# The first MoE's router split into two halves of the tokens

## The edit

The router works on one half of the tokens at a time, with a semaphore count for each half. The first half's gates are stored ahead of the experts; the second half is turned by TensorE behind the first experts' first matmuls, and stored by the sync queue behind the third spread. The logits of the halves go to two banks, and the turned gates to banks 4 to 7 and from there to `hnT` rather than `h_gated`. The first four experts' weights are asked for ahead of the gates' store: in the first pass also ahead of the fills, in the second as soon as the normalised tokens begin.

```diff
@@ router0_vector (each operation on [:, ts] in place of all tiles)
-        def router0_vector(c, stage):
-            c.link(nc.vector.memset(pick0[:, :, E8:W0], SENTINEL))
-            c.eng.wait_ge(M0["logits"], stage + 1)
...
+        def router0_vector(c, H):
+            half = H % HALVES
+            ts = slice(half * HALF_TILES, (half + 1) * HALF_TILES)
...
+            c.eng.wait_ge(M0["logits"], H + 1)
+            nc.vector.tensor_copy(logit0[:, ts, :], bank[2 + half][:, 0:HALF_TILES * E8].rearrange("p (j e) -> p j e", e=E8))\
+                .then_inc(M0["logit"], 1)
...
@@ router0_scalar
+            act.wait_ge(M0["logit"], H + 1)
+            nc.scalar.activation(gate0[:, ts, :], logit0[:, ts, :], ACT.Sigmoid).then_inc(M0["sigmoid"], 1)
+            act.wait_ge(M0["picked"], H + 1)
+            nc.scalar.activation(root0[:, ts, :], gate0[:, ts, :], ACT.Sqrt).then_inc(M0["rooted"], 1)
+            act.wait_ge(M0["hnlower"], (H // HALVES + 1) * QUADS)
+            for k in range(HQ):
+                act.wait_ge(M0["wT"], H * HQ + k + 1)
+                q = half * HQ + k
+                nc.scalar.activation(hnT[0:E8, q * COLS:(q + 1) * COLS], bank[4 + k][0:E8, :], ACT.Copy)\
+                    .then_inc(M0["wTcopy"], 1)
...
@@ router0_sync
-            for q in range(QUADS):
-                sp.wait_ge(M0["wTcopy"], stage * QUADS + q + 1)
+            for k in range(HQ):
+                q = (H % HALVES) * HQ + k
+                sp.wait_ge(M0["wTcopy"], H * HQ + k + 1)
                 sp.dma_start(roots[q * pieces:(q + 1) * pieces, 0:E8, :].rearrange("c e t -> e c t"),
-                             h_gated[0:E8, q % 4, :].rearrange("e (c t) -> e c t", t=PIECE))\
-                    .then_inc(M0[f"stored{q % 4}"], 16)
+                             hnT[0:E8, q * COLS:(q + 1) * COLS].rearrange("e (c t) -> e c t", t=PIECE))\
+                    .then_inc(M0[f"stored{k}"], 16)
             for u in range(4):
-                sp.wait_ge(M0[f"stored{u}"], 16 * (stage + 1) * QUADS // 4)
+                sp.wait_ge(M0[f"stored{u}"], 16 * (H + 1))
...
@@ experts0_sync
+        def load_weights0(sp, N, e):
+            after(sp, M0["wlower"], N - SLOTS + 1)
+            sp.dma_start(raw[:, N % SLOTS, :], a["moe0_experts"][e]).then_inc(M0[f"load{N % SLOTS}"], 16)
+
+        def load_first_weights0(sp, n):
+            for N, e in experts_of(n)[:SLOTS]:
+                load_weights0(sp, N, e)
...
-                after(sp, M0["wlower"], N - SLOTS + 1)
-                sp.dma_start(raw[:, N % SLOTS, :], a["moe0_experts"][e]).then_inc(M0[f"load{N % SLOTS}"], 16)
+                if n % HALVES or e >= SLOTS:
+                    load_weights0(sp, N, e)
...
+                if n % HALVES == 0 and e == SPREADS - 1:
+                    router0_sync(sp, n + 1)
@@ experts0_tensor
+                if k < HQ and n % HALVES == 0:
+                    pe.wait_ge(M0["wTcopy"], (n + 1) * HQ + quad + 1)
...
+            if n % HALVES == 0:
+                router0_tensor(pe, n + 1)
@@ sync stream
+            load_first_weights0(sp, 0)
             sp.wait_ge(s_fill, 1)
             for k in range(FIRST_FILLS):
                 fill_slots(sp, k * FIRST_FILL, FIRST_FILL)
...
-            router0_sync(sp, 1)
+            sp.wait_ge(M0["xn"], QUADS + 1)
+            load_first_weights0(sp, 2)
+            router0_sync(sp, 2)
@@ tensor stream (second pass; the first calls it with 0 as before)
-            router0_tensor(pe, 1)
+            router0_tensor(pe, 2)
@@ scalar stream
             router0_scalar(act, 0)
-            experts0_scalar(act, 0, False, True)
+            weights_upper0(act, E9 * 0)
+            router0_scalar(act, 1)
+            experts0_scalar(act, 0, True, True)
...
-            router0_scalar(act, 1)
-            experts0_scalar(act, 2, False, False)
+            router0_scalar(act, 2)
+            weights_upper0(act, E9 * 2)
+            router0_scalar(act, 3)
+            experts0_scalar(act, 2, True, False)
@@ vector stream
             router0_vector(c, 0)
+            router0_vector(c, 1)
...
-            router0_vector(c, 1)
+            router0_vector(c, 2)
+            router0_vector(c, 3)
```

More of the change, by code:

```diff
@@ L394, in ln0_tensor @@
                     for t in range((q - 1) * QUAD, q * QUAD):
-                        last = nc.tensor.matmul(bank[2][:, t * E8:(t + 1) * E8], hnT[:, t * P:(t + 1) * P], moe0_router[:],
-                                                start=True, stop=True)
-            last.then_inc(M0["logits"], 1)
+                        at = (t % HALF_TILES) * E8
+                        last = nc.tensor.matmul(bank[2 + t // HALF_TILES][:, at:at + E8], hnT[:, t * P:(t + 1) * P],
+                                                moe0_router[:], start=True, stop=True)
+                    if q % HQ == 0:
+                        last.then_inc(M0["logits"], 1)
         def ln0_scalar(act, stage):
@@ L411, in ln0_gpsimd @@
                     .then_inc(M0["hnlower"], 1)
-        def router0_vector(c, stage):
-            c.link(nc.vector.memset(pick0[:, :, E8:W0], SENTINEL))
-            c.eng.wait_ge(M0["logits"], stage + 1)
[L416 to L420, removed]
+        def router0_vector(c, H):
+            half = H % HALVES
+            ts = slice(half * HALF_TILES, (half + 1) * HALF_TILES)
+            tiles = range(half * HALF_TILES, (half + 1) * HALF_TILES)
+            c.link(nc.vector.memset(pick0[:, ts, E8:W0], SENTINEL))
+            c.eng.wait_ge(M0["logits"], H + 1)
+            nc.vector.tensor_copy(logit0[:, ts, :], bank[2 + half][:, 0:HALF_TILES * E8].rearrange("p (j e) -> p j e", e=E8))\
+                .then_inc(M0["logit"], 1)
+            c.eng.wait_ge(M0["logit"], H + 1)
+            bias = moe0_bias[:].unsqueeze(1).broadcast_to([P, HALF_TILES, E8])
+            c.link(nc.vector.tensor_tensor(pick0[:, ts, 0:E8], logit0[:, ts, :], bias, ALU.add))
+            for t in tiles:
@@ L421, in router0_vector @@
                 c.add(nc.vector.max(top8[:, t, :], pick0[:, t, 0:E8]))
             c.wait()
-            c.link(nc.vector.memset(top8[:, :, MOE0.top:8], SENTINEL))
-            for t in range(TILES):
+            c.link(nc.vector.memset(top8[:, ts, MOE0.top:8], SENTINEL))
+            for t in tiles:
                 c.add(nc.vector.match_replace(pick0[:, t, :], top8[:, t, :], pick0[:, t, :], PICKED))
             c.wait()
-            c.eng.wait_ge(M0["sigmoid"], stage + 1)
-            c.link(nc.vector.scalar_tensor_tensor(gate0[:], pick0[:, :, 0:E8], PICKED, gate0[:], ALU.is_equal, ALU.mult))
@@ L429, in router0_vector @@
[L429 to L432, removed]
-                .then_inc(M0["picked"], 1)
-            c.eng.wait_ge(M0["rooted"], stage + 1)
-            c.eng.wait_ge(M0["picked"], stage + 1)
@@ L437, in router0_vector @@
[L437 to L441, removed]
-                .then_inc(M0["weights"], 1)
[L444 to L448, removed]
-            for q in range(QUADS):
[L450 to L461, removed]
+            c.eng.wait_ge(M0["sigmoid"], H + 1)
+            g, r, l = gate0[:, ts, :], root0[:, ts, :], logit0[:, ts, :]
+            c.link(nc.vector.scalar_tensor_tensor(g, pick0[:, ts, 0:E8], PICKED, g, ALU.is_equal, ALU.mult))
+            c.link(nc.vector.tensor_reduce(wsum[:, ts], g, AX, ALU.add))
@@ new lines, in router0_vector @@
+            c.link(nc.vector.tensor_scalar(wsum[:, ts], wsum[:, ts], MOE0.eps, 1.0 / MOE0.scale, ALU.add, ALU.mult))
+            c.link(nc.vector.reciprocal(wrec[:, ts], wsum[:, ts]))
+            nc.vector.tensor_tensor(g, g, wrec[:, ts].unsqueeze(2).broadcast_to([P, HALF_TILES, E8]), ALU.mult)\
+                .then_inc(M0["picked"], 1)
+            c.eng.wait_ge(M0["rooted"], H + 1)
+            c.eng.wait_ge(M0["picked"], H + 1)
+            c.link(nc.vector.tensor_scalar(l, r, TINY, None, ALU.max))
@@ new lines, in router0_vector, with router0_scalar @@
+            c.link(nc.vector.reciprocal(l, l))
+            c.link(nc.vector.tensor_tensor(l, l, g, ALU.mult))
+            c.link(nc.vector.tensor_tensor(l, l, r, ALU.add))
+            nc.vector.scalar_tensor_tensor(g, pick0[:, ts, 0:E8], PICKED, l, ALU.is_equal, ALU.mult)\
+                .then_inc(M0["weights"], 1)
+        def router0_scalar(act, H):
+            half = H % HALVES
+            ts = slice(half * HALF_TILES, (half + 1) * HALF_TILES)
+            act.wait_ge(M0["logit"], H + 1)
[8 more added lines that the diff above has]
+                    .then_inc(M0["wTcopy"], 1)
@@ L462, in router0_tensor @@
+        def router0_tensor(pe, H):
+            half = H % HALVES
+            pe.wait_ge(M0["weights"], H + 1)
+            for k in range(HQ):
+                if half:
+                    pe.wait_ge(M0["wTcopy"], (H - 1) * HQ + k + 1)
                 for j in range(QUAD):
-                    last = nc.tensor.transpose(wT_bank(q)[0:E8, j * P:(j + 1) * P], gate0[:, q * QUAD + j, :], ident[:])
```

(21 more changed lines are left out.)

## The program it belongs to

```python
logits = jnp.einsum('btd,ed->bte', x, gate_w)
_, idx = jax.lax.top_k(logits + lb_bias, K)               # K = 2 of 8
w = jax.nn.sigmoid(jnp.take_along_axis(logits, idx, axis=-1))
w = w / (jnp.sum(w, axis=-1, keepdims=True) + 1e-06)
...
hidden = jnp.square(jax.nn.relu(jnp.einsum('nd,ehd->neh', xf, w1)))
expert_out = jnp.einsum('neh,edh->ned', hidden, w2)
moe_out = jnp.einsum('ned,ne->nd', expert_out, we)
...
return moe_out + shared
...
x = x + 0.5 * _L0_ffn_ref(_layernorm(x), ...)
x = x + _L0_attn_ref(_layernorm(x), ...)
x = x + 0.5 * _L0_ffn_ref(_layernorm(x), ...)
```

## Where the time went without the edit

| what | value |
|---|---|
| time, median of three | 2489.69 us |
| the profiled execution: time, span | 2487.82 us, 2485.8 us |
| busy: PE, DVE, ACT, POOL | 65%, 62%, 35%, 45% |
| first pass: router's gates start, first expert's multiply | 47.19 us, 81.11 us |
| second pass: the same | 760.62 us, 792.45 us |
| `spread<-roots`, 32 issues of 1 MB, median from issue to landing | 8.6 us |
| `slots_in<-fill`, the six issues of 3 MB, median | 26.6 us |

### Profiler output for the unedited kernel

The page is one execution under the profiler, slowest core; times in us unless marked ns, Lnnn a source line. Parts: engine busy times, 40 slices in busy tenths (PEclk is TensorE's granted clock), DMA queues, the critical chain, the costliest instruction groups (busy, mean ns, idle before and its releaser), DMA issues.

```text
span 2485.8 us, 42729 instructions
## 1 busy us (share of the span) xinstructions
PE 1617.4 (65%) x12518; PEld 1311.2 (53%) x12518; DVE 1544.5 (62%) x5426; ACT 870.2 (35%) x1805; POOL 1130.4 (45%) x1159
## 2 busy tenths in 40 slices
PE   3886888888886874457767757750675776777100
PEld 3564777777775653346656645540454665666100
DVE  5464444445454779747767766773796677677333
ACT  2673455455434644112221217720682221212000
POOL 1341000000002337777646634417774773765576
PEclk9897899999986987678887868875898888878555
DMA  9854977777703622479989855401444997998321
GB/s 339 213 131 80 142 130 128 132 127 129 128 26 86 130 76 95 133 235 321 303 256 298 275 164 109 89 12 52 136 121 131 306 318 263 306 281 259 98 60 56
DMA packets 363822, 414.73 MB, mean 167 GB/s; under 512 B 49668, under 2 KB 298440, under 8 KB 363592
## 3 DMA queue, kind: packets, MB, share of 16 engines
q1 hardware_dynamic: 281576, 323.85, 49.5%
q0 software_dynamic: 32768, 67.17, 9.1%
q10 hardware_dynamic: 49248, 20.99, 3.4%
HBM read 237.49 MB, written 174.33 MB: 166 GB/s over the span
## 4 chain that ended last, share of the span: by engine, by line
PE 38%; DVE 23%; POOL 12%; issue 12%; ACT 5%; DMA 5%; SPq 3%; DVEq 2%; ACTq 1%; POOLq 0%
POOL yr L1061 6%; POOL slots_in L1049 5%; PE bank L924 5%; PE bank L912 5%; DVE x L998 4%; PE bank L1113 4%; PE bank L936 4%; DVE junk L788 2%; PE bank L1148 2%; PE bank L1141 2%; PE bank L1121 2%; DVE yg L1035 2%; DVE score L1018 2%; DVE score L1302 2%; DVEq L850 1%
## 5 line engine op out<-in xcount | busy, mean ns | idle before, releaser
L1061 POOL DMA_INDIRECT yr<-slots_out,row x512 | 485.1, 948 | 397.2 <-issue 146.4
L1049 POOL DMA_INDIRECT slots_in<-xn_all,into x512 | 499.3, 975 | 247.5 <-issue 175.0
L912 PE MATMUL bank<-ident,xg 128*128 128x128 f32 x1152 | 198.7, 329 | 229.1 <-DVE half_T L1011 142.5
L912 PEld LDWEIGHTS bank<-ident,xg 128*128 128x128 f32 x1152 | 157.6, 168 | 252.7 <-issue 212.2
L1302 DVE SCALAR_TENSOR_TENSOR score<-score,causal 128x384 f32<-128x384 f32 x256 | 140.7, 590 | 237.9 <-ACT score L1204 237.8
L998 DVE SCALAR_TENSOR_TENSOR x<-yr,gate,x 128x128 f32<-128x128 f32 x512 | 180.2, 352 | 161.6 <-DMA yr<-slots_out,row 145.8
L1035 DVE COPY yg<-bank 128x512 f32<-128x512 f32 x288 | 184.3, 682 | 153.6 <-PE bank L936 137.7
L959 ACT ACTIVATE half_T<-bank 128x512 f32<-128x512 f32 x144 | 86.0, 597 | 547.1 <-PE bank L912 365.8
L1292 POOL TENSOR_TENSOR qk_parts<-qk_rest,qk_parts 128x512 bf16<-128x512 f32 x32 | 36.3, 1156 | 428.6 <-ACT qk_parts L1234 428.6
L1113 PE MATMUL bank<-v,score 128*128 128x65 f32 x1536 | 205.7, 286 | 14.9 <-DVE y_tok L1320 9.3
L1113 PEld LDWEIGHTS bank<-v,score 128*128 128x128 f32 x1536 | 194.1, 203 | 23.9 <-DVE score L1302 10.9
(11 more groups left out here) (191 smaller groups left out, 3144.4 us busy)
## 6 DMA issues: line engine op xcount, KB each, us to landing
xg<-slots_in SPq DMA_DIRECT2D x144, 512.0 KB
slots_out<-yg SPq DMA_DIRECT2D x144, 512.0 KB
spread<-roots SPq DMA_DIRECT2D x32, 1024.0 KB, 8.6
slots_in<-fill SPq DMA_DIRECT2D x16, 1536.0 KB, 5.4
slots_in<-fill SPq DMA_DIRECT2D x6, 3072.0 KB, 26.6
wd<-in_moe_experts ACTq DMA_DIRECT2D x576, 32.0 KB
wd<-in_moe_experts SPq DMA_DIRECT2D x576, 32.0 KB
bounce<-qk_parts SPq DMA_DIRECT2D x32, 384.0 KB, 3.0
```

The lines of the kernel that those rows point to most:

```text
L912: last = nc.tensor.transpose(bank[j // QUAD][:, (j % QUAD) * P:(j % QUAD + 1) * P], xg[:, G % 4, j * D:(j + 1) * D], ident[:])
L1049: nc.gpsimd.indirect_dma_start(slots_in, bass.IndirectOffsetOnAxis(into8[:, half, at:at + 1], 0), xn_all[:, own_tiles(r) + t, :], None).th ...
L1061: nc.gpsimd.indirect_dma_start(yr[:, R % 3, k, :], None, slots_out[half], bass.IndirectOffsetOnAxis(row8[:, half, at:at + 1], 0))\
```

## Forecast, written ahead of the run

The prediction took each pass's serial wait for gates and their spread as the bound: 2489.7 - 12.5 (second pass) + 1 (first pass) = 2478 us, range 2471 to 2485; faster by over 0.2% had chance 0.88.

## Timing with the edit

Faster: a run takes 0.72% less time than it did.

The changed kernel took 2463.87 us (median of five runs, 2462.41 to 2473.30) against 2487.78 us before (five runs, 2485.11 to 2492.45). The ratio of the runs is 0.9928 with a 95% interval from 0.9902 to 0.9953, which is 18 us less, between 12 and 24.

The account below looks back on a forecast made before the run.

Parts of the forecast that it names:

- the chain passes on what it gets: Behind each router pass: the chain is serial, so time gained or lost in a pass reaches the total, 2478 us.
- The second pass's gain of 14 us at the first spread: Second pass's router: with halves, gates stored by 770, first spread asked for 14 us earlier, landing near 778.
- 5.5 us for each queued spread: Second pass's sync queue: at 189 GB/s a spread takes 5.5 us, so the third lands near 789, the store near 790.
- a fourth spread that comes late: Fourth spread near 798 in the second pass, gaining 12.5 us, not 14; near 99 in the first, plus 1 us.
- The sync queue's wait for the store: Second half's store queues behind 3 MB; strongest contrary case: fourth and fifth experts starve some 8 us per pass, 2492 us.
- The first pass held back by the fills: First pass: fills hold the DMA engines until about 68 us, the early store sits behind; first spread gains some 2 us.
- the weights in front would push the fills back 1 to 2 us: First pass's queue: the first experts' weights, put ahead of the fills, push them back 1 to 2 us.
- The weights asked for early: Both passes: the first weights asked for early save nothing of their own, since the spread lands after them.

## Review

### Why the forecast missed

**The main cause of the result** is the second pass's router. (Each pass runs the router over all tokens and then eight experts and a shared one.) With the tokens in halves the first spread, the broadcast by which the experts' hidden layer is multiplied, is asked for 31.3 us behind the pass's first normalised tile in place of 45.1. Those 14 us reach the steady beat of the experts undiminished: the sixth spread's request, just ahead of the fourth expert's first multiply, comes 14.1 us earlier by the trace, and with the change in the second pass alone the kernel saved 17 us (11 to 23) of the 18 (12 to 24) that the whole change saved. The first pass adds 2.6 us in the trace; alone it saved 4 us (-1 to 8). What follows the second pass took 1675.7 us, before 1675.3: the chain passes on what it gets, as the forecast said.

**The second pass's gain of 14 us at the first spread: right.** The forecast put the table load where ScalarE's drain ends, the gates at 10 us less and the spread 14 us earlier; 13.8 was measured. It comes from two things. When the first half's ranking was held until all logits were there, the request came at 35.9 us: 4.6 us are overlap with the logits, and 9.2 are left for having half the work in front of the spread (0.4 of them for the weights, which no longer stand there). The Trainium skill, "ScalarE: Activation LUTs", section "What ACT_TABLE_LOAD costs", gives about 1283 ns for a load, and a drain of about 1380 ns with it. The trace has 1.28 us for the load, and the activation starts 1.30 us after the load does (748.55 to 749.85), straight behind the instruction in front of it; no drain shows, so the measurement decides.

**The step that failed: 5.5 us for each queued spread, and so a fourth spread that comes late.** The forecast let the second half's store land 20 us behind the first spread's request, once the third spread had landed, with the fourth spread held up behind it. For this it took the 189 GB/s of a window of the kernel before that ends with the first spread's landing. Measured were 15.9 us (760.13 to 776.06). The second and the third spread landed 4.7 and 3.5 us behind the one before them, not 5.5, and the store 1.2 us ahead of the third spread (775.90 and 777.06), not 1 behind it. The number of queued spreads doesn't explain this: in the kernel before, too, all three were asked for by 789.8, within the window of 787.0 to 792.4 that gave the 189. The rate is some 150 to 190 GB/s until the first landing and some 300 behind it (302 from 792.40 to 799.00 in the kernel before, 261 to 328 in windows of 2 us after); why it rises there these runs don't show. The fourth spread landed at 784.63, 2.6 us ahead of its first use at 787.21, and the fourth expert waits 0.75 us for ScalarE and not for it. In the first pass it landed at 93.86, ahead of its use at 95.92. The sync queue's wait for the store is there, but it costs nothing. This term took 1.5 us from the second pass and turned the first pass from a gain of 2.6 into a loss of 1: 5 us in all.

**The first pass held back by the fills: right, and shown.** The fills are six writes of 3 MB of zeros, asked for on the same queue ahead of the first pass's store. The first half's store starts at 52.3 us, but its spread is asked for only at 70.5. With three of the six fills moved behind the pass's experts the request came at 56.5 and the pass was 14.1 us shorter, of which some 2 us (an estimate: the undivided router took 2.1 us longer to its first multiply beside the fills than in the second pass, where there are none) would have come without the halves. The Trainium skill, "DMA: Bandwidth & Descriptors", section "Queues, rings and completion order", says that on each DMA engine descriptors are consumed in ring order, and that a transfer's semaphore increment lands after the earlier writes. By that a 16 KB store waits for 18 MB of fills in front of it, and the trace agrees: the last fill landed at 70.15, the last of the four stores at 70.37. That the weights in front would push the fills back 1 to 2 us was right too: 70.15 against 68.59 before.

**The weights asked for early: right that they are worth little.** Alone they saved 2.0 us of the second pass and cost 1.1 in the first (4 us saved by the times, -0.5 to 9). Put back in the changed kernel they cost 1.0 us in the second pass and nothing in the first. The forecast had given them nothing; it missed that the spreads come a little closer without weights between them: the third landed 8.3 us behind the first with the change, and 9.3 with the weights put back.

**The range was too narrow for the clock.** It reached 7 us to either side and held no term for TensorE's granted clock (the share of its full 2.4 GHz that it is given). The profiled run of the change gained 6.9 us in the attention, whose code is the same, 5.6 of them in its last 25 us: its last 20 us ran at 1.00 where the run before had a mean of 0.65, with 12 us at 0.50, the level of 1.2 GHz. No run ties that to the change. With the change in the second pass alone, the attention started where it did before and still took 5 us less, with 0.91 over its last 20 us; with the change in the first pass alone it started earlier and took as long as before; in three more kernels with the changed router it took 533.5 to 533.7 us, as before. With only the weights asked for early it took 530.3, with 0.65 at its end, and 3.5 of the 3.7 us it gained lay in its first 92 us: the clock at the end isn't its only scatter. The part behind the second pass, unchanged too, took 1672.4 to 1685.9 us in the eight traces. The five runs of the changed kernel fall into two groups that follow the mean granted clock: three at 2462.4 to 2463.9 us with 0.809 to 0.812, two at 2472.6 to 2473.3 with 0.807. The median fell into the lower group; it shows 24 us where the two passes account for 16.7 and the ratio for 18. So of the 14.1 us between forecast and median, 1.9 are the time before (2489.69 by three runs, 2487.78 by five), 5.2 are the late fourth spread, and 6.9 are the attention of this run. Without the failed step the forecast would have been 2473 us, and only a range of some 10 us to either side would have held the median. What decides whether the clock is low at the attention's end in a given run stays open.

### What to carry to other kernels

Where a chain of small steps stands in front of a large transfer, send the first part through as soon as it is whole and hide the second behind the transfer: the gain is the overlap and the halved length of every step, and a wait in the sync queue behind the transfer is free as long as the buffers in front of it last. Take the time of queued transfers from one landing to the next (here 3.5 to 5 us for 1 MB), not from the rate ahead of the first landing. Look at what else stands in the queue ahead of a small store: here three early fills let the split gain 2.6 us in a pass that was 14.1 us shorter without them. Put the scatter of the whole kernel's time into the range of a forecast of under 1%.

### What the runs showed of the hardware

With three 1 MB broadcasts asked for within 6 us, the DMA engines moved 189 GB/s in the 5.4 us up to the first landing and 302 in the 6.6 us behind it, in the kernel before; after the change 148 to 150 and then 261 to 328. Four 16 KB stores behind six fills of 3 MB took until the last fill's landing, 18 us, and 4 us where the fills had landed before. TensorE's mean granted clock over the last 20 us of an unchanged stage was 0.65 in one run and 0.91 and 1.00 in others, which took 4 to 6 us less there. Over whole runs of the changed kernel a mean granted clock of 0.807 in place of 0.809 to 0.812 went with some 10 us; the link is loose, as the kernel before took 2487.73 us in a run at 0.813 and 2480.15 in one at 0.809. Twenty-three runs of the kernel before on one chip spread from 2480.15 to 2496.23 us.
